# A later start for GpSimd's products and a later low half on VectorE, in the loop of an attention and FFN kernel

### Which function is being tuned?

```python
def _L0_xattn_ref(k, v, q, ssm_kernel, D, head_dim):      # k = v = ctx, q = layernorm(x)
    kv = jnp.einsum('bhil,bhjl->bijhl', k_, v_)            # products of a head's 8 channels
    kv_f = jnp.fft.rfft(kv, n=fft_size)
    kernel_f = jnp.fft.rfft(ssm_kernel, n=fft_size)
    y = jnp.fft.irfft(kv_f * kernel_f, n=fft_size)[..., :L]   # causal convolution along l
    out = y + kv * D[None, None, None, :, None]
    out = jnp.einsum('bijhl,bhil->bjhl', out, q_)
    ...
def _L0_ffn_ref(x, ...):
    ...
    h = jax.nn.silu(gate) * up                             # FP4 weights, dequantized
    y = jnp.einsum('bsi,hi->bsh', h, w_down)
    rms = jnp.sqrt(jnp.mean(y * y, axis=-1, keepdims=True) + EPS)
    return y / rms

x = x + _L0_xattn_ref(ctx_2048, ctx_2048, _layernorm(x), L0_xattn_ssm_kernel, L0_xattn_D, 8)
x = x + _L0_ffn_ref(_layernorm(x), ...)
```

### What does the change do?

GpSimd's wait in the loop becomes stricter from the third head on: it starts head s only when the convolution of head s - 2 has ended. VectorE makes the low half of head s + 2 at the end of period s, behind the gating, in place of the low half of head s + 1 between the terms and `gated_low`; the low half of the second head stands before the first terms. Only the loop (`not first`) is touched.

```diff
             with pool.Fori(1, GROUPS - 1) as g:
                 pool.wait_ge(ctx_placed, 4 * g + 8)
                 for s in range(HG):
+                    if s >= 2:
+                        pool.wait_ge(conv_done, 8 * g + 7 + s)
                     head(8 * g + 8 + s, s)
...
                 gated(N + 2, 2)
                 if first:
                     split_low(n, 0)
+                else:
+                    split_low(n + 1, 1)
                 for s in range(HG):
...
                     terms(n + s, s, g + 1)
                     if not first:
-                        if s + 1 < HG:
-                            split_low(n + s + 1, (s + 1) % 2)
                         gated_low(N + s + 2, s + 2)
                     sum_terms(n + s, s)
                     gated(N + s + 3, s + 3)
+                    if not first and s + 2 < HG:
+                        split_low(n + s + 2, s % 2)
                 gated_low(N + IT - 1, IT - 1)
```

### Where does the old version spend its time?

One profiled execution on the slowest core, in us unless ns is written; L12 is line 12 of the kernel. 1 busy time (PEld: TensorE's weight loads), 2 busy tenths in 40 slices (PEclk: granted clock), 3 DMA queues, 4 the chain that ended last, 5 costly groups with the idle time before them and its releaser, 6 DMA issues.

```text
span 670.8 us, 8830 instructions
## 1 busy us (share of the span) xinstructions
PE 541.7 (81%) x3130; PEld 306.2 (46%) x3130; DVE 536.5 (80%) x1041; ACT 237.8 (35%) x399; POOL 204.2 (30%) x122
## 2 busy tenths in 40 slices
PE   1464465455987789999899889998998899999995
PEld 1343244343554445554455545544554455444442
DVE  7699999999889998695899997858999978422232
ACT  2524644565643322135522121355221213422200
POOL 3473564453375875000333420003344200000000
PEclk9767777755988999999999999999999999999998
DMA  8200002002100100005111000052110000200001
GB/s 178 56 17 27 22 16 80 0 1 50 45 17 18 30 17 16 1 1 172 49 32 32 17 16 2 0 168 51 31 31 16 16 0 1 63 1 1 0 17 47
DMA packets 19504, 22.72 MB, mean 34 GB/s; under 512 B 4554, under 2 KB 13258, under 8 KB 19466
## 3 DMA queue, kind: packets, MB, share of 16 engines
q1 hardware_dynamic: 17162, 18.06, 10.3%
q10 hardware_dynamic: 2304, 4.20, 2.2%
HBM read 17.97 MB, written 4.28 MB: 33 GB/s over the span
## 4 chain that ended last, share of the span: by engine, by line
DVE 45%; PE 31%; issue 10%; ACT 5%; POOL 4%; DMA 2%; SPq 1%; ACTq 0%; DVEq 0%; POOLq 0%
PE psF L1045 15%; PE psF L1033 11%; DVE z L538 9%; DVE hT L627 6%; DVE z L526 5%; PE psA L990 4%; DVE z L541 3%; DVE z L522 3%; DVE ze L540 3%; DMA ct<-in_ctx_dram 2%; DVE hT L631 2%; DVE xlT L628 2%; DVE hT L644 2%; DVE aT L545 2%; DVE z L530 1%
## 5 line engine op out<-in xcount | busy, mean ns | idle before, releaser
L1033 PE MATMUL psF<-xlT,wgu 128*128 128x512 f16 x1056 | 236.0, 382 | 8.5 <-ACT wd L757 8.5
L990 PE MATMUL psA<-kv,toe 128*128 128x288 f16 x960 | 142.8, 313 | 66.8 <-POOL kv L369 29.3
L1033 PEld LDWEIGHTS psF<-xlT,wgu 128*128 128x128 f16 x1056 | 103.8, 99 | 130.5 <-issue 13.2
L990 PEld LDWEIGHTS psA<-kv,toe 128*128 128x128 f16 x960 | 99.5, 106 | 110.5 <-issue 53.1
L329 POOL TENSOR_TENSOR prod<-kT 128x1024 f32<-128x1024 f32 x32 | 79.5, 2484 | 227.8 <-ACT kT L757 116.3
L1045 PE MATMUL psF<-wd,hT 128*128 128x512 f16 x528 | 115.6, 379 | 0.0
L1045 PEld LDWEIGHTS psF<-wd,hT 128*128 128x128 f16 x528 | 51.5, 98 | 60.9
L757 ACT ACTIVATE hT<-sg 128x512 f16<-128x512 f32 x44 | 27.8, 632 | 133.4 <-DVE sg L638 133.4
L538 DVE TENSOR_TENSOR z<-z 128x1024 f32<-128x1024 f32 x32 | 69.4, 2170 | 0.3
L757 ACT ACTIVATE kv<-prod 128x1152 f16<-128x1152 f32 x32 | 37.2, 1161 | 87.2 <-POOL prod L332 87.2
L638 DVE SCALAR_TENSOR_TENSOR sg<-psF,cst,sg 128x512 f32<-128x512 f32 x44 | 32.8, 746 | 34.9 <-PE psF L1033 30.2
(11 more groups left out here) (121 smaller groups left out, 554.7 us busy)
## 6 DMA issues: line engine op xcount, KB each, us to landing
toe<-toe_scratch SPq DMA_DIRECT2D x32, 256.0 KB, 3.2
ct<-in_ctx_dram SPq DMA_DIRECT2D x16, 256.0 KB, 4.4
xt<-in_x_dram SPq DMA_DIRECT2D x16, 256.0 KB, 4.7
out_dram<-xt ACTq DMA_DIRECT2D x16, 256.0 KB, 2.9
xlT<-_ffn_gate_up_packed_dram SPq DMA_DIRECT2D x1, 704.0 KB, 9.4
packed_d<-n_L_ffn_down_packed_dram SPq DMA_DIRECT2D x1, 352.0 KB, 6.9
toe_scratch<-aT SPq DMA_DIRECT2D x1, 80.0 KB, 6.1
aT<-_L_xattn_ssm_kernel_dram SPq DMA_DIRECT2D x1, 64.0 KB, 1.9
```

Of the source, the lines that this page charges most:

```text
L990: last = T.matmul(psA[:, l, 0:NP_], toe[:, par, a, (l - m) * P:(l - m + 1) * P], kv[:, par, b, m * NP_:(m + 1) * NP_], start=(m == 0 and i ...
L1033: last = T.matmul(psF[:, 2 * par + which, :], wgu[:, a, k, c0:c0 + P], xlT[:, b, k, :], start=(k == 0 and i == 0), stop=(k == LB - 1 and i ...
```

### What were the times without the change?

| what | value |
| --- | --- |
| median of three runs | 671.04 us (670.4 to 672.85) |
| span of the profiled execution | 670.8 us |
| PE busy | 541.7 us, 81% |
| DVE busy | 536.5 us, 80% |
| ACT busy | 237.8 us, 35% |
| POOL busy | 204.2 us, 30% |
| chain that ended last | DVE 45%, PE 31%, issue 10%, ACT 5%, POOL 4% |

### What was expected?

The prediction took VectorE to bound the loop where the change acts. Per turn 6 x (10.47 - 8.75) = 10.3 us, taken as 9.2 for the turn's start and early periods, 18.4 in all: 652.6 us, range 649 to 660.

### Did it help?

Run time went down by 2.5%.

The changed kernel took 655.2 us (median of four runs, 653.55 to 658.23) against 671.17 us before (median of four). The estimated ratio is 0.9748, with a 95% interval of 0.9706 to 0.979; the two medians divided give 0.9762, inside that interval. The forecast was 652.6 us, with a range of 649 to 660.

The account below looks back on a forecast made before the run.

Parts of the forecast that it names:

- The main cause: In the loop, GpSimd's large product beside VectorE's first sum of z: 3.26 us against 1.22 alone.
- The rival: Collision-put-back run in the loop: gain comes from the earlier low half; still 8.86 us a period, about 655 us; no chance given.
- One comparison: The loop period without GpSimd work does the same VectorE list, 8.48 us busy in 8.65 us, TensorE gapless.
- 8.3 to 8.8 with an estimated 0.4: VectorE's need per loop period in us, with about 0.4 us still held by GpSimd's small product.
- most of a period to spare: With the low half moved to the loop period's end, TensorE has most of a period to spare.
- That the terms don't collide: In the loop, the terms read PSUM, so the large product should hide under about 2.4 us of them.
- The start of a turn: Second low half waits for ScalarE's copy before the first terms, delaying VectorE some 2 us; TensorE should feel little.
- six periods of 10.47 us in a turn: Six of a loop turn's eight head periods last 10.47 us, with VectorE busy 10.30.
- the new period at 8.75: The loop period falls to about 8.75 us, with VectorE needing 8.3 to 8.8 and TensorE 8.65.
- discount for the early periods: Early periods of a turn were partly TensorE's already; with the turn's start, 10.3 us per turn is taken as 9.2.

### Why was the prediction right, and where its sum was off?

**The main cause was named.** In the loop VectorE set the period, and what made it long was a collision inside its instructions: GpSimd's large product (128x1024) was released by VectorE's low half (`split_low`) just before VectorE's sums (`sum_terms`), whose first reads two SBUF operands. The first sum took 3.26 us there, and 1.22 us in the one period of a turn without GpSimd work. In the changed kernel the product starts with the `terms`, the products by q, which read one operand from PSUM; the product takes 2.24 us, the sum 1.48 us, and the period falls from 10.47 to 8.86 us. With the new order kept but the product started after the gated tile's low half, so that it met the sums again, the kernel took 672.1 us, the time of before. With the old order kept but the large product left out of the loop from the third head of a turn on, it took 653.9 us in its one run, and a turn 71.27 us, exactly that of the changed kernel.

**The rival falls.** One could read the waits of the kernel before (TensorE waits 15.0 us for the low half) as saying that the low half came too late and that making it earlier was the gain. In the run with the collision put back the low half stood in its new place just as well, and TensorE still lost 15.1 us in 12 waits, only to the terms instead. The wait named whatever VectorE delivered last; its cause was the length of VectorE's list.

**One comparison was not like for like.** The prediction took the last period of a turn, 8.65 us with VectorE busy for 8.48, as the same list of VectorE's work without the collision. It is another list:

```profile
409.47 0.41 DVE L530 TENSOR_TENSOR z<-psA,qT 128x256 f32<-128x256 f32 x1
409.80 0.68 DVE L644 TENSOR_TENSOR hT<-sg,hT 128x512 f16<-128x512 f32 x1
410.40 1.22 DVE L538 TENSOR_TENSOR z<-z 128x1024 f32<-128x1024 f32 x1
411.56 7.00 PEld L1045 LDWEIGHTS psF<-wd,hT 128*128 128x128 f16 x33
```

No low half (1.35 us elsewhere) stands between the third of the terms and the gated tile's low half, since this turn has no next head, and the stretch holds most of a second gated low half and 1.16 us of a second first sum instead. That its length came out near that of the list without the collision, 8.29 us (8.55 less 0.26 in the changed kernel), is luck. The stretch also ends in the down projection and not in a convolution that waits for VectorE. So it showed that the sum takes 1.22 us alone and what TensorE needs, but not that VectorE's whole list would fit. That it does came out with the change: those 8.55 us from terms to terms, 0.26 us of them behind the small product, where the prediction had 8.3 to 8.8 with an estimated 0.4.

**The low half and the product come earlier, not later.** "Later" in the title, and the prediction's "most of a period to spare" for TensorE, fit the place in VectorE's list only. A head's low half moved from right behind the three terms of the head before it to right in front of them: it ends 4.09 us before its convolution starts (375.51 to 379.60), about half a period, where it ended 0.06 us before (381.92 to 381.98). The large product that it releases moves up with it.

**The two halves of the change are not equal.** The prediction treated them as one. GpSimd's added wait alone left the kernel at 671.9 us, a ratio of 1.0001 (0.9974 to 1.0027). VectorE's new order alone gave 655.3 us, as the whole change does. GpSimd already waits for the low half, and in the new order that low half ends right before the terms: the product starts there without the added wait.

**That the terms don't collide held.** The prediction took this from one operation of the first group, 1.22 us beside a GpSimd operation of 2.38 us. In the changed kernel all 32 of these operations take 1.21 to 1.23 us, and all 15 large products between 330 and 560 us take 2.23 to 2.25. The Trainium skill, page "SBUF — State Buffer", section "Who interferes with whom", says that a DVE instruction with two SBUF inputs contends with a GpSimd instruction that reads SBUF, and one with at most one SBUF input, outside the 2-port modes, does not. By that rule the terms should run free and the sums not, and the traces agree, with 1.21 against 3.26 us.

**The start of a turn was judged rightly.** The prediction feared a delay of some 2 us on VectorE there, covered by TensorE's pair of FFN products. VectorE waits 1.75 us for ScalarE's copy, and the first terms stand 6.34 us after the first convolution's start (334.90 to 341.24) where they stood 4.40 us after it (331.98 to 336.38). The second convolution starts 9.28 us after the first, before 9.29: it cost nothing.

**Two terms of the sum were mis-sized.** The prediction counted six periods of 10.47 us in a turn and put the new period at 8.75. There were five such periods: the starts of the convolutions lie 9.29, 9.31, then five times 10.47 us apart, with 8.87 to the down projection. And the new period is 8.86 us, because the stretch of 8.65 us that was read as TensorE's own ended where the next weight load begins, and the next matmul starts 0.22 us later. The right sum for a turn is 5 x 1.61, 0.45 for the second period, from 9.31 to 8.86, and 0.02 for the rest: 8.52 us, and 8.53 was measured, where the prediction had 10.3 and took 9.2 after a discount for the early periods. That discount of 1.1 us, for which it gave no row, about covers the period too many; the rest of the error is the 0.11 us in each period.

**The rest lies outside the loop.** The loop's two turns give 17.06 us, the medians 16.0. In the profiled executions GpSimd's first product, in code that the change doesn't touch, starts at 24.48 us before and at 27.19 after, and the loop's first convolution 2.92 us later; the span is therefore only 14.4 us shorter. In the four experiments that first product began anywhere from 22.96 to 26.09 us, and the four executions of the changed kernel spanned 651.8 to 656.4 us, of which the profile shows the longest. So this looks like a spread from execution to execution; each kernel has one trace, and that is not shown. At the start of GpSimd's gap of 8 to 11 us before that product each of the six traces has two MODIFY_POOL_CONFIG instructions in its queue (at 15.1 us before, at 15.8 after); what fills the gap stays open.

### What carries over to other kernels?

Where an instruction of VectorE takes far longer in one period than in another of the same shape, look at what GpSimd runs beside it before looking at the waits: here the wait list named the last delivery, not the reason for its lateness. Before a stretch is taken for another's undisturbed twin, check that it holds the same instructions. Put GpSimd's work on SBUF beside VectorE's operations that read one operand from PSUM, as the terms here, and remember that moving the instruction that releases GpSimd moves GpSimd's work with it. When a period is read as one engine's floor, measure it from matmul to matmul, or from weight load to weight load, not from one to the other.

### What did the runs show of the hardware?

The collision has no fixed loser. When the product was released after the gated tile's low half, VectorE's first sum started 0.24 us ahead of it and kept its 1.22 us; the product then took 3.07 us instead of 2.24, and VectorE's next operation, 0.42 us long otherwise, took 2.34. Which instruction carries the stall depends on which of the two starts first: the sum by 0.24 us there, the product by 0.44 us in the kernel before. The period was long either way, 10.33 and 10.47 us. The Trainium skill, page "SBUF — State Buffer", section "🔬 SBUF: two separate sides", says that the two engines share a pair of SBUF ports, and that whichever instruction starts first gets it for its whole length while the other fully blocks; this trace agrees roughly: the product ended 2.09 us after the sum (374.73 to 376.82), near its own 2.24, and VectorE's next operation 0.28 us after the product (377.10), near its own 0.42.

A small collision can be free: the changed kernel keeps 0.26 us of it in each of the contended periods, and so did the run without the large product (a first sum of 1.48 us behind the small one). TensorE's 8.86 us hides both.
